# Expert routing done batch by batch inside latent attention's unit loop

**Trace summary.** The page is one execution under the profiler, slowest core; times in us unless marked ns, Lnnn a source line. Parts: engine busy times, 40 slices in busy tenths (PEclk is TensorE's granted clock), DMA queues, the critical chain, the costliest instruction groups (busy, mean ns, idle before and its releaser), DMA issues. The chain is left out here.

```text
span 1845.3 us, 25067 instructions
## 1 busy us (share of the span) xinstructions
PE 1559.2 (84%) x8906; PEld 934.5 (51%) x8906; DVE 1119.5 (61%) x2032; ACT 820.1 (44%) x1415; POOL 262.8 (14%) x235
## 2 busy tenths in 40 slices
PE   3687874999999999999999998868999996249991
PEld 2445443554446454465445553355666765227670
DVE  4554465668775787757976578757767675301114
ACT  1454442454553445534454354414666663113332
POOL 3100000211121211212111121110000000332220
PEclk9998886999999999999999999977999998569995
DMA  4100002000100001000000000033000004322214
GB/s 117 46 1 1 1 1 60 1 13 13 29 13 6 13 13 35 12 7 7 13 13 13 7 12 7 18 113 65 1 1 2 1 1 143 128 79 64 63 59 147
DMA packets 63256, 61.77 MB, mean 33 GB/s; under 512 B 20544, under 2 KB 54336, under 8 KB 62880
## 3 DMA queue, kind: packets, MB, share of 16 engines
q1 hardware_dynamic: 59728, 50.83, 9.5%
q0 software_dynamic: 3408, 9.34, 1.4%
HBM read 41.21 MB, written 18.81 MB: 33 GB/s over the span
## 5 line engine op out<-in xcount | busy, mean ns | idle before, releaser
L1073 DVE TENSOR_SCALAR xa_ex<-xa_ex 128x1024 f32<-128x1024 f32 x256 | 183.2, 716 | 179.0 <-ACT xa_ex L960 177.6
L960 ACT ACTIVATE xa_ex<-xa_p_s 128x1024 f32<-128x1024 f32 x256 | 261.1, 1023 | 46.1 <-PE xa_p_s L818 45.9
L818 PE MATMUL xa_p_s<-xa_qT,xa_kT 64*128 64x512 f32 x1024 | 256.5, 618 | 10.2 <-ACT xa_kT L915 5.7
L829 PE MATMUL xa_p_o<-xa_ex,xa_kv 128*64 128x512 f32 x1024 | 250.6, 607 | 13.1 <-DVE xa_ex L1073 13.1
L1082 DVE TENSOR_TENSOR xa_acc<-xa_acc,xa_ex 128x1024 f32<-128x1024 f32 x192 | 256.2, 1334 | 6.6
L908 ACT ACTIVATE xa_kv<-xa_p_bg 128x512 f32<-128x512 f32 x128 | 77.1, 603 | 231.8 <-PE xa_p_bg L768 231.8
L757 POOL TENSOR_TENSOR xa_kv<-xa_t 128x256 f32<-128x256 f32 x64 | 67.3, 1052 | 725.3 <-DVE xa_t L989 725.3
L829 PEld LDWEIGHTS xa_p_o<-xa_ex,xa_kv 128*64 128x64 f32 x1024 | 61.4, 136 | 186.0 <-issue 149.0
L818 PEld LDWEIGHTS xa_p_s<-xa_qT,xa_kT 64*128 64x128 f32 x1024 | 87.3, 186 | 118.0 <-issue 61.1
L1467 ACT ACTIVATE la_prob<-la_p_s,la_nmx 128x512 f32<-128x512 f32 (+3 forms) x256 | 117.8, 534 | 29.8 <-DVE la_nmx L1559 29.8
L1559 DVE TENSOR_REDUCE la_nmx<-la_p_s 128x2 f32<-128x1024 f32 (+3 forms) x128 | 102.3, 820 | 33.7 <-PE la_p_s L1383 32.7
(11 more groups left out here) (293 smaller groups left out, 2596.0 us busy)
## 6 DMA issues: line engine op xcount, KB each, us to landing
xa_rcp<-xa_inverse_rows SPq DMA_DIRECT2D x62, 128.0 KB, 2.8
rows<-la_blank SPq DMA_DIRECT2D x39, 129.0 KB, 5.1
me_xt<-rows SPq DMA_DIRECT2D x39, 129.0 KB, 2.1
xw_cx<-in_ctx SPq DMA_DIRECT2D x4, 1024.0 KB, 5.6
me_w1s<-in_L_ffn_w SPq DMA_DIRECT2D x8, 512.0 KB, 10.2
me_w2s<-in_L_ffn_w SPq DMA_DIRECT2D x8, 512.0 KB, 9.7
me_w1s<-routed SPq DMA_DIRECT2D x8, 512.0 KB, 7.8
xw_cx<-in_L_xattn_Wkv SPq DMA_DIRECT2D x4, 512.0 KB, 5.3
```

The source lines that it names most:

```text
L818: last = nc.tensor.matmul(p_s[:, u % 2, j, :], kT[rows, p % 2, c * P:(c + 1) * P], qT[rows, p % 2, :], start=True, stop=True)
L829: last = nc.tensor.matmul(p_o[j * XD:(j + 1) * XD, :], kv[:, p % 2, c, P + j * XD:P + (j + 1) * XD], ex[:, u % 4, j, :], start=(c == 0), s ...
L960: nc.scalar.activation(ex[:, u % 4, :, :], p_s[:, u % 2, :, :], ACT.Exp, scale=XD ** -0.5).then_inc(m["exp_ready"], 1)
L1073: nc.vector.tensor_scalar(e, e, LO, HI, ALU.max, ALU.min).then_inc(m["clipped"], 1)
```

**Old kernel.**

| what | value |
|---|---|
| time, median of 3 runs | 1847.9 us (1846.29 to 1848.13) |
| the profiled execution, time and span | 1847.04 us, 1845.3 us |
| TensorE busy | 1559.2 us (84%) |
| VectorE busy | 1119.5 us (61%) |
| ScalarE busy | 820.1 us (44%) |
| GpSimd busy | 262.8 us (14%) |
| mean granted clock of TensorE | 0.924 |
| first statistics of routing | at 1548.57 us of the span |
| first tile of the experts' rows landed | at 1639.24 us of the span |

**Computes.**

```python
def _mla(h, Wq, Wdkv, Wuk, Wuv, Wo):      # 16 heads of 16, causal
    q = (h @ Wq).reshape(B, S, HEADS, hd)
    c = h @ Wdkv
    k, v = (c @ Wuk), (c @ Wuv)           # reshaped to heads
    a = softmax(where(causal, q k^T / sqrt(hd), -1e9))
    return (a v).reshape(B, S, D) @ Wo

def _moe(h, gate_w, w1, w2):              # w1: 8 x 256 x 512, w2: 8 x 512 x 256
    t = h.reshape(B * S, D)
    logits = t @ gate_w
    top_v, top_i = jax.lax.top_k(logits, 2)
    gates = softmax(top_v)
    combine = zeros((T, 8)).at[arange(T)[:, None], top_i].add(gates)
    hid = silu(einsum('td,edh->teh', t, w1))
    ye = einsum('teh,ehd->ted', hid, w2)
    return einsum('te,ted->td', combine, ye)

x = x + _mla(_rmsnorm(x, g1), Wq, Wdkv, Wuk, Wuv, Wo)
x = x + _moe(_rmsnorm(x, g2), gate_w, w1, w2)
```

**Patch.** Routing leaves the expert block and joins the unit loop of latent attention. At units 13 to 23 of a batch's window the batch before it is routed: statistics, root (two times two Newton steps instead of four in a row), rows, transposes (`TT`), logits (`LG`), pick, gates, ranks (`RK`) and slots, for 4 row tiles at a time. The tail grows from 18 to 26 steps and holds the last batch's routing. Each expert has a fixed region of 2048 slots, so a slot is known before the other batches are counted: the rank within the batch, plus a running count, plus 2048 times the expert. The 8 scatters of a batch are issued once its slots are known. The blank rows written ahead cover 129 tiles (17 MB) instead of 39 (5 MB). After the last batch a table gives each of the 39 tiles its expert and the row at which it begins, and the tile is read by an indirect DMA of GpSimd instead of a plain one of SyncE. The expert block loads the matrices first, with one semaphore for each expert, and starts on the tiles at once. `pT` loses a quarter that nothing used.

```diff
+class Routing:
+        self.run = sc.sb("run", [P, NT + 1, NE])
+        self.num = sc.sb("num", [P, NE])
+        self.spare = sc.sb("spare", [P, SLOT_TILES])
+        self.expert_i = sc.sb("expert_i", [P, SLOT_TILES], I32)
+        self.place_i = sc.sb("place_i", [P, SLOT_TILES], I32)
...
-        TAIL = 18
+        TAIL = 26
+        STATS, ROOT, ROWS, PICK, GATES, SLOTS = 13, 14, 15, 19, 21, 23
+        route = {17: [("TT", k) for k in range(KD)], 19: [("LG", 0)], 22: [("RK", 0)]}
...
+            if b >= 1:
+                out += [(b - 1, f) for f in route.get(w, [])]
+            if b > B:
+                out += [(b - 1, f) for f in route.get(w + UB, [])]
...
-            for i in range(SLOT_TILES):
+            for i in range(NE * NT + 1):
                 sp.dma_start(rows_dram[i * P:(i + 1) * P, :], blank[:, :]).then_inc(m["rows_blank"], 16)
...
+            pool.wait_ge(m["rows_blank"], 16 * (NE * NT + 1))
+            for b in range(B):
+                pool.wait_ge(m["copied"], UP + b + 1)
+                pool.wait_ge(m["slots_ready"], UP + b + 1)
+                for i in range(TB):
+                    for j in range(2):
+                        pool.indirect_dma_start(rows_dram[:, :], bass.IndirectOffsetOnAxis(ap=slot_i[:, b, j, i:i + 1], axis=0),
+                                                xe[:, j, i, :], None).then_inc(m["scattered"], 16)
+            pool.wait_ge(m["scattered"], 16 * 2 * NT)
...
+                elif f[0] == "LG":
+                    out_of((b, ("TT", KD - 1)))
+                    for i in range(TB):
+                        for k in range(KD):
+                            last = nc.tensor.matmul(out[:, i * NE:(i + 1) * NE], tT[:, k, i * P:(i + 1) * P], gate[:, k, :], start=(k == 0), stop=(k == KD - 1))
+                elif f[0] == "RK":
+                    pe.wait_ge(m["chosen"], UP + b + 1)
+                    rows = chosen[:, :, :].rearrange("p t e -> p (t e)")
+                    nc.tensor.matmul(out[:, 0:TB * NE], ones[:, :], rows, start=True, stop=True)
+                    last = nc.tensor.matmul(out[:, TB * NE:2 * TB * NE], before[:, :], rows, start=True, stop=True)
...
+            def route_slots(b):
+                for i in range(TB):
+                    t = b * TB + i
+                    nc.vector.tensor_tensor(place[:, i, :], rk[:, 1, i, :], run[:, t, :], ALU.add)
+                    ch.step(nc.vector.tensor_tensor(run[:, t + 1, :], run[:, t, :], rk[:, 0, i, :], ALU.add))
+                ch.step(nc.vector.tensor_tensor(place[:, :, :], place[:, :, :], base[:, :].unsqueeze(1).broadcast_to([P, TB, NE]), ALU.add))
+                for j in range(2):
+                    last = nc.vector.tensor_tensor(oh[:, j, :, :], oh[:, j, :, :], place[:, :, :], ALU.mult)
+                ch.step(last)
+                ch.step(nc.vector.tensor_reduce(slot[:, :, :], oh[:, :, :, :], AX.X, ALU.add))
+                nc.vector.tensor_copy(slot_i[:, b, :, :], slot[:, :, :]).then_inc(m["slots_ready"], 1)
...
+                for rb in range(B):
+                    at = g - (rb + 1) * UB
+                    if at == STATS:
+                        route_stats(rb)
+                    if at == ROOT:
+                        route_root(rb, 2, True)
+                    if at == ROWS:
+                        route_root(rb, 2, False)
+                        route_rows(rb)
+                    if at == PICK:
+                        route_pick(rb)
+                    if at == GATES:
+                        route_gates(rb)
+                    if at == SLOTS:
+                        route_slots(rb)
+                        if rb == B - 1:
+                            tile_tables()
...
-            sp.wait_ge(m["scattered"], 16 * 2 * NT)
-            for i in range(N):
...
-                sp.dma_start(xt[:, i % NX, :], rows_dram[i * P:(i + 1) * P, :]).then_inc(rows_loaded[i % NX], 16)
...
+            def gather(i):
+                pool.indirect_dma_start(xt[:, i % NX, :], None, rows_dram[:, :], bass.IndirectOffsetOnAxis(ap=place_i[:, i:i + 1], axis=0))\
+                    .then_inc(rows_loaded[i % NX], 16)
+
+            for i in range(NX):
+                gather(i)
             for i in range(N):
...
+                if i + NX < N:
+                    pool.wait_ge(m["x_turned"], UP + i + 1)
+                    gather(i + NX)
...
+                if i < NE:
+                    pe.wait_ge(w_loaded[i], 32)
...
-            pe.wait_ge(m["tiles_ready"], UP + 1)
-            pe.wait_ge(m["w_loaded"], 16 * 2 * NE)
```

More of the change, by code:

```diff
@@ L1148, in _, with __init__ @@
             out_norm(NT - TB, NT)
+NE, EH = 8, 512
+EC = EH // P
+SLOT_TILES = 2 * NT + NE - 1
+ROW = D + 2
+CAP = NT * P
+class Routing:
+    def __init__(self, nc, ctx, sems):
+        sc = Scope(nc, ctx, "rt", sems)
+        self.run = sc.sb("run", [P, NT + 1, NE])
[3 more added lines that the diff above has]
+        self.place_i = sc.sb("place_i", [P, SLOT_TILES], I32)
 LH, LD = 16, 16
@@ L1198, in latent_attention @@
         mask_b = sc.sb("mask_b", [P, P], BF16)
+        run, num = routing.run, routing.num
+        g2 = sc.sb("g2", [P, KD])
+        gate = sc.sb("gate", [P, KD, NE])
+        xe = sc.sb("xe", [P, 2, TB, ROW])
+        tT = xn[:, :, :].rearrange("p a b -> p (a b)").rearrange("p (k s) -> p k s", k=KD)
+        N, spare, expert_i, place_i = SLOT_TILES, routing.spare, routing.expert_i, routing.place_i
+        starts = sc.sb("starts", [P, N])
+        lower = sc.sb("lower", [P, NE, NE])
+        size = sc.sb("size", [P, NE])
+        size_i = sc.sb("size_i", [P, NE], I32)
+        first_row = sc.sb("first_row", [P, NE])
+        spread = sc.sb("spread", [P, NE, NE])
+        reached = sc.sb("reached", [P, N, NE])
+        begin = sc.sb("begin", [P, N])
+        expert = sc.sb("expert", [P, N])
+        dests = sc.sb("dests", [P, 2, NT])
+        base = sc.sb("base", [P, NE])
+        before = sc.sb("before", [P, P])
+        ones = sc.sb("ones", [P, P])
+        lg = sc.sb("lg", [P, TB, NE])
+        mx = sc.sb("mx", [P, TB, NE])
+        ix = sc.sb("ix", [P, TB, NE], mybir.dt.uint32)
+        top = sc.sb("top", [P, TB, 2])
+        gt = sc.sb("gt", [P, 3, TB])
+        oh = sc.sb("oh", [P, 2, TB, NE])
+        chosen = sc.sb("chosen", [P, TB, NE])
+        place = sc.sb("place", [P, TB, NE])
+        rk = sc.sb("rk", [P, 2, TB, NE])
+        slot = sc.sb("slot", [P, 2, TB])
+        slot_i = sc.sb("slot_i", [P, B, 2, TB], I32)
         p_s = sc.ps("p_s", [P, 2, 2, S])
@@ L1452, in evacuate @@
                     ins = nc.scalar.activation(onT[:, f[1], :], src, ACT.Copy)
+                elif f[0] == "TT":
+                    if b + 2 < B:
+                        act.wait_ge(m["full"], UP + ring.no[b + 2, ("T", KD - 1)] + 1)
+                    ins = nc.scalar.activation(tT[:, f[1], :], src, ACT.Identity, scale=g2[:, f[1]:f[1] + 1])
                 else:
@@ L1485, in _, with second_rows, exp_difference @@
             act.wait_ge(m["pool_steps"], UP + POOL_STEPS)
+            act.wait_ge(m["gate_loaded"], 32)
+            def second_rows(b):
+                act.wait_ge(m["scaled"], UP + b + 1)
+                act.wait_ge(m["scattered"], 16 * 2 * TB * b)
+                for i in range(TB):
+                    t = b * TB + i
+                    last = nc.scalar.activation(xe[:, 1, i, 0:D], X[:, t, :], ACT.Copy, scale=rstd[:, t:t + 1])
+                last.then_inc(m["copied"], 1)
+            def exp_difference(b):
+                act.wait_ge(m["diff_ready"], UP + b + 1)
+                nc.scalar.activation(gt[:, 2, :], gt[:, 1, :], ACT.Exp).then_inc(m["ediff_ready"], 1)
             for g in range(NU + TAIL):
@@ L1511, in rows @@
                     dve.wait_ge(m["full"], UP + ring.no[b - 1, ("T", KD - 1)] + 1)
+                if b > 2:
+                    dve.wait_ge(m["full"], UP + ring.no[b - 3, ("LG", 0)] + 1)
                 for i in range(TB):
@@ L1551, in evacuate, with route_stats @@
                 ins.then_inc(m["free_dve"], 1)
-                if f[0] == "N":
+                if f[0] in ("N", "LG", "RK"):
                     dve.wait_ge(m["free_dve"], UP + ring.dve[n + 1])
+            def route_stats(b):
+                dve.wait_ge(m["free_dve"], UP + ring.dve[ring.no[b, ("Y", 1)] + 1])
+                row_stats(nc, ch, [X[:, b * TB + i, :] for i in range(TB)], st, mv, tmp)
+                ch.step(nc.vector.tensor_tensor(tmp[:, 0:TB], mv[:, 0:TB, 0], mv[:, 0:TB, 0], ALU.mult))
+                ch.step(nc.vector.scalar_tensor_tensor(mv[:, 0:TB, 1], mv[:, 0:TB, 1], 1e-6, tmp[:, 0:TB], ALU.add, ALU.add))
@@ new lines, in route_root, with route_rows @@
+            def route_root(b, steps, start):
+                r = rstd[:, b * TB:(b + 1) * TB]
+                if start:
+                    rsqrt_guess(nc, ch, r, mv[:, 0:TB, 1], tmp[:, 0:TB])
+                rsqrt_newton(nc, ch, r, mv[:, 0:TB, 1], tmp[:, 0:TB], steps)
+                if not start:
```

(114 more changed lines are left out.)

149 lines of the change are left out of this document (46 added, 103 removed).

**Predicted.** The prediction took a serial 90.7 us chain between attention and the experts' tiles as the bound: cut to 41 us, it gains 50 us, less 8 for TensorE and 12 for VectorE in the loop, net 30: 1818 us, between 1797 and 1840.

**After the run.** Change in run time: +0.28%.

The changed kernel takes 1850.12 us (median of 20 runs, 1847.42 to 1858.29), the kernel before 1846.13 us (20 runs beside it): ratio 1.0028, 95% interval 1.0017 to 1.004. It is slower by 4 to 5 us. The profiled execution has a span of 1849.1 us, against 1845.3 us before.

The account below looks back on a forecast made before the run.

Parts of the forecast that it names:

- the chain between attention and the experts' tiles: Serial stretch from first routing statistics to first rows landed, forecast to shrink from 90.7 to 41 us, a gain of 50 us.
- one batch's routing: Last batch's routing, left behind the last output projection; its steps wait for each other, estimated at 20 us.
- the experts' tiles would start as soon as rows and the first matrices were there: Start of the tile loop: first expert's 1 MB takes 3 us beside the first gather, with latency some 6 us.
- routing in the loop would cost 20 us: Three batches' routing in attention's unit loop gives back 8 us for TensorE and 12 us for VectorE, net gain 30 us.
- VectorE's share: In the unit loop, short dependent routing steps hold up the maxima that scores need, 12 us for three batches.
- the 4 us a batch of the forecast: Delay in the unit loop from a batch's short dependent VectorE steps, some 14 us in ten units.
- TensorE's share: Transposes and logits of three batches add their time to the busy unit loop, 8 us at its full clock.
- The way to the other side: Unit loop: VectorE and ScalarE steps make TensorE wait, clock falls, 20 us or more a batch, 1860 us; slower 0.06.

**Why the prediction was wrong.**

The main cause: the change won 50.6 us between attention and the experts' rows, as forecast, and paid 32.5 us for it in attention's loop and 20.1 us in a new wait of the experts' first tile; the forecast had put 20 us on the loop and nothing on the first tile. Kept apart, each price is shown by a run: with the routing of the first three batches left out of the loop the kernel took 1812.67 us, with the wait out as well 1791.39 us, against 1850.12 us for the change and 1846.13 us before.

- That the chain between attention and the experts' tiles would shrink from 90.7 to 41 us was right. From the last add of the output projection to the first turned row tile it went from 91.9 to 41.3 us; one batch's routing took 19.6 us until its slots (forecast 20).
- That the experts' tiles would start as soon as rows and the first matrices were there was the step that failed outright: it put the wait for x2 at nothing. x2 is the copy of X (2 MB) from ahead of attention that VectorE adds to X in the expert block. In the kernel before, x2 was loaded ahead of the matrices, and VectorE added it at 1592.2 us, under the scatters of routing. The change left that add as VectorE's first work in the expert block, put its load behind 16 loads of matrices, and took away the routing that had hidden both. x2 landed at 1648.03 us, VectorE added it for 4.42 us, and the first tile, whose rows were there at 1621.27 us, had its hidden rows copied from 1652.55 us on. This lies in the diff: the load moves down in SyncE's list, and the add stays at the head of VectorE's. The term missing in the sum was 20 us. With the add moved behind the tile loop the kernel took 1838.92 us, with the load moved ahead of the matrices 1839.81 us. The Trainium skill says on the page "TensorE: Matmul & The Clock Gate", section "Architectural detail: the array is 16× 32×32, not 1× 128×128", that VectorE's queue is strictly first in, first out. The trace agrees: VectorE waited 44.0 us for x2, the last 26.8 of them with the first tile's rows landed and its work standing behind.
- That routing in the loop would cost 20 us, 8 for TensorE's transposes and logits and 12 for VectorE's chains of short steps, was right in kind and too small: 31.9 us from the first add of the output projection to the last (215.2 against 183.3 us).
- VectorE's share came out near the forecast. Taking out its chains for three batches, with ScalarE's rows and the scatters that belong to them, and leaving TensorE's work gave back 12.0 us. They held TensorE up, as forecast: it stood idle for 15.6 us of the loop with them and for 6.9 us without. But the 4 us a batch of the forecast were put down without a working, so that the number fits is in part luck.
- TensorE's share was mis-sized, 20.1 us instead of 8. The estimate counted only the time that the transposes and logits keep TensorE busy, and took the loop's full clock as given. With the clock kept up (next point) the share is 12.5 us: TensorE is busy for 10.9 us more, of which the transposes, logits and ranks themselves take 3.5 us a batch (1.07, 1.88 and 0.53 us), and idle for 1.6 us more, mostly in waits of some 0.55 us ahead of the logits for a PSUM bank that ScalarE had yet to empty.
- The other 7.6 us of that share are the clock. With VectorE's chains out, the granted clock fell behind the 16 matmuls of 8 columns that make a batch's logits, from 1.00 to between 0.50 and 0.83 in windows of 5 us, and the attention matmuls behind them ran slower. With two matmuls of 512 columns instead, which take TensorE just as long, the clock stayed at 1.00 behind the logits, and the loop took 195.6 us instead of 203.2, with the same idle time of 6.9 us. The way to the other side that the prediction named had the clock fall because VectorE and ScalarE make TensorE wait; here it fell with VectorE's chains taken out.
- In the changed kernel itself both happen. The clock fell to 0.50 at the end of the second and the third batch's logits, though not of the first's. It also fell behind waits: 0.51 from 1412 to 1416 us, after TensorE had been busy for 2.01 of the 4 us before, behind the chain that works out the slots. How much of the 31.9 us wide logits would give back there was not tried.

The shares of the loop are read from one profile each. Two more profiles of the changed kernel's loop, with the same instructions in it, took 219.0 us, so each share is sure to some 4 us; their mean granted clock in the loop was 0.92, against 0.94 in the profile with 215.2 us, and the difference is busy time of TensorE.

**What to carry to other kernels.**

When work that ran ahead of a loop is taken away, look at what else lay under it: each engine's first instruction after the cut, and where its data stands in the load queue, become the new start of the loop. A stage whose TensorE is busy all the time has no room for work fitted in between; price each piece by its busy time, the waits for its buffers and what it does to the clock. Many narrow matmuls in a row can cost more behind them than in them (here 7.6 us of clock against 5.9 us of their own for three batches); the same product with the wide operand moving is worth a trial.

**What was not expected of the hardware.**

With VectorE's chains out of the loop, the granted clock fell behind 16 matmuls of 8 columns, with TensorE busy for 4.45 of the 5 us around them, and it stayed at 1.00 behind 2 matmuls of 512 columns with the same 4.45 of 5 us (windows from 1470 and from 1465 us). In the changed kernel it once stayed at 1.00 behind the 16 narrow ones too, again with 4.45 of 5 us (window from 1390 us), so the clock does not fall behind them every time. On the page "TensorE: Matmul & The Clock Gate", Part 1, the Trainium skill says that the clock is throttled by default and that activity releases it, by how busy the array has lately been. These windows, alike in busy time and unlike in clock, show that the profile's busy time doesn't tell the cases apart. The kernel before had a sign of it: while it routed, with 32 transposes and 64 matmuls of 8 columns, TensorE was busy for 19.90 of 20 us at a clock of 0.50 (1560 to 1580 us).

SyncE needed from 1614.90 to 1634.10 us to issue the 17 loads ahead of x2: the first seven took 0.38 to 0.56 us each to issue, the later ones 0.65 to 2.39 us, while the core's transfers ran at 359 GB/s. A load's place in this list is therefore also its time of issue.
